# The z projection moved into the scan, the other projections as products of hi and lo parts, the convolution as one product

### What is the reference?

```python
zxbcdt = hidden_states @ W_in.T              # 512 -> 1024 + 128 + 128 + 1024 + 128
z, x, Bm, Cm, dtl = jnp.split(zxbcdt, splits, axis=-1)
dt_full = dtl @ W_dt.T + b_dt
delta = jax.nn.softplus(dt_full + b_dt)
x = jnp.repeat(x.transpose(0, 2, 1).reshape(b, NXB, D_STATE, l), REP, axis=1).reshape(b, D_INNER, l)
x = conv(x, conv_w)                          # causal, 4 taps, each of the 1024 channels by itself
x = jax.nn.silu(x + conv_b[None, :, None])
def step(state, inp):                        # over the 1024 tokens, 16 states for each channel
    u, dlt, Bs, Cs = inp
    dA = jnp.exp(dlt.reshape(b, NC, DPG)[..., None] * A_g)
    du = (dlt * u).reshape(b, NC, DPG)
    state = dA * state + du[..., None] * Bs[:, :, None, :]
    y = jnp.einsum('bgdn,bgn->bgd', state, Cs).reshape(b, D_INNER)
    return (state, y)
y = y + x.transpose(0, 2, 1) * D_param
y = y * jax.nn.silu(z)
return y @ W_out.T
```

### Which lines change?

- z is no longer projected in `project_in`, nor written as silu(z). The transposed normalised x is written to DRAM (`s_ys`), the scan stage loads it once, and in each group TensorE computes the z of the next group in two halves of 512 tokens: four float32 products each, one after each of the states 1 to 4 and 8 to 11. ScalarE reads the halves after the exponentials of states 6 and 12 (tanh and a multiplication by 0.5), GpSimd finishes silu(z) after its inputs of states 13 and 14.
- To free a PSUM bank for z, the decay has three banks of 512 instead of four: the two decays in flight share the middle one, and each exponential is issued as two halves.
- The other products with W_in (dt, x, B and the eight tiles of C) are made of hi and lo parts in float32r with `exact_product`: three products of parts for each of the four slices of 128 rows, 12 in all. Weights and x are split by ScalarE (copy), and VectorE or GpSimd (subtraction).
- The convolution and the repetition are one product per tile: x is written to DRAM, read back as 4 taps x 16 rows of shifted x, and multiplied by a 64-row matrix of the taps. The softplus is rearranged.

```diff
@@ project_in @@
         def _(sp):
...
+                s.hold(sp, t_read, Z + (g + 1) * KD + NT)
+                sp.dma_start(cols(xn_T, tok, CH), xT[:, :, :]).then_inc(xT_out, 16)
...
+                sp.dma_start(x_rows[:, bass.ds(at + HALO, CH)], dtl_x[:, 1, :]).then_inc(xr_out, 16)
...
+                for half in range(2):
+                    for j in range(D_CONV):
+                        src = x_rows[half * (P // 2):(half + 1) * (P // 2), bass.ds(at + j, CH)]
+                        first = half * TAPS + j * D_STATE
+                        sp.dma_start(x4[first:first + D_STATE, :, :], src.rearrange("(c k) t -> k c t", k=D_STATE)).then_inc(x4_in, 16)
...
-                for c in range(NC_T):
-
-                    s.hold(sp, a_read, Z + g * A_JOBS + J_Z + c + NA + 1)
-                    sp.dma_start(a["s_z"][c, :, bass.ds(tok, CH)], z[:, c % 2, :]).then_inc(z_out[c % 2], 16)
...
         def _(pe):
...
                 def project(dst, m):
-                    for k in range(KD):
-                        last = nc.tensor.matmul(dst, w_in[:, k, m * P:(m + 1) * P], xnT[:, ch, k, :],
-                                                start=(k == 0), stop=(k == KD - 1))
-                    return last
+                    c = slice(m * P, (m + 1) * P)
+                    return exact_product(nc, dst, [(w_hi[:, k, c], w_lo[:, k, c]) for k in range(KD)],
+                                         [(xT_hi[:, ch, k, :], xT_lo[:, ch, k, :]) for k in range(KD)])
...
-                for c in range(NC_T):
-                    nc.tensor.matmul(slot_a(J_XR + c), rep[:, c, :], dtl_x[:, 1, :],
-                                     start=True, stop=True).then_inc(a_full, 1)
...
-                for c in range(NC_T):
-                    project(slot_a(J_Z + c), M_Z + c).then_inc(a_full, 1)
...
+                pe.wait_ge(x4_in, Z + (g + 1) * 2 * D_CONV * 16)
+                for c in range(NC_T):
+                    r = slice(c // HC * TAPS, (c // HC + 1) * TAPS)
+                    nc.tensor.matmul(slot_a(J_U + c), tapsT[r, c % HC, :], x4[r, c % HC, :],
+                                     start=True, stop=True).then_inc(a_full, 1)
...
         def _(dve):
...
-                    for j in range(D_CONV):
-                        step = (g * NC_T + c) * D_CONV + j
-                        if j == 0:
-                            nc.vector.tensor_scalar(conv[:, c, :], xr[:, c, 0:CH], cw[:, c, 0:1], None,
-                                                    ALU.mult).then_inc(conv_step, 1)
-                        else:
...
@@ selective_scan @@
+    Z_PE, Z_ACT, Z_POOL = ((1, 2, 3, 4), (8, 9, 10, 11)), (6, 12), (13, 14)
...
-        decay = s.ps("decay", [P, RD, L])
+        decay = s.ps("decay", [P, 3, 512])
+        ps_z = s.ps("ps_z", [P, 512])
...
         def _(act):
...
+            def gate(c, b, half):
+
+                G = c * B + b
+                t = slice(half * 512, half * 512 + 512)
+                act.wait_ge(z_full, Z + G * 2 + half + 1)
+
+                act.wait_ge(sz_ok, Z + G * 2)
+                act.wait_ge(fin_ok, Z + G - 1 + FIN)
+                nc.scalar.activation(sz[:, b, t], ps_z[:, :], ACT.Tanh, scale=0.5).then_inc(zt_ok, 1)
+                nc.scalar.mul(z[:, t], ps_z[:, :], 0.5).then_inc(z_read, 1)
...
                 for n in range(N):
-
-                    act.wait_ge(scan_ok, Z + g * N + n + 1 + R - RD)
-                    nc.scalar.activation(decay[:, n % RD, :], delta[:, b, :], ACT.Exp, scale=a_cur[:, b, n:n + 1]).then_inc(exp_ok, 1)
-
+                    odd = n % 2
+                    for alone, half in enumerate((odd, 1 - odd)):
+
+                        act.wait_ge(scan_ok, Z + g * N + n + R - 1 + alone)
+                        last = nc.scalar.activation(decay[:, odd + half, :], delta[:, b, half * 512:half * 512 + 512], ACT.Exp,
+                                                    scale=a_cur[:, b, n:n + 1])
+                    last.then_inc(exp_ok, 1)
+                    if n in Z_ACT and after:
+                        gate(*after, Z_ACT.index(n))
+
+            gate(0, 0, 0)
+            gate(0, 0, 1)
...
         def _(pool):
...
+                    nc.gpsimd.tensor_tensor(sz[:, b, :], sz[:, b, :], z[:, :], ALU.mult).then_inc(sz_ok, 1)
...
+                    nc.gpsimd.tensor_tensor(sz[:, b, :], sz[:, b, :], z[:, :], ALU.add).then_inc(sz_ok, 1)
...
         def _(pe):
...
+            def gate(c, b, half, k):
+
+                G = c * B + b
+                if k == 0:
+                    pe.wait_ge(z_read, Z + G * 2 + half)
+                    pe.wait_ge(wz_in, Z + (c + 1) * 16)
+                    pe.wait_ge(xT_in[b], Z + 32)
+                t = b * L + half * 512
+                last = nc.tensor.matmul(ps_z[:, :], w_z[:, k, :], xT[:, k, t:t + 512], start=(k == 0), stop=(k == KD - 1))
+                if k == KD - 1:
+                    last.then_inc(z_full, 1)
...
                     last.then_inc(sum_ok, 1)
+                    for half in range(2):
+                        if n in Z_PE[half] and after:
+                            gate(*after, half, Z_PE[half].index(n))
```

More of the change, by code:

```diff
@@ L134, in project_in @@
 def project_in(nc, a):
-    M_Z, M_C, M_DT, M_X, M_B = 0, NC_T, 2 * NC_T, 2 * NC_T + 1, 2 * NC_T + 2
+    M_C, M_DT, M_X, M_B = 0, NC_T, NC_T + 1, NC_T + 2
     NT, NV, NA = 2, 2, 4
-    T_JOBS, V_JOBS, A_JOBS = KD, NC_T + 1, 2 + 3 * NC_T
-    J_DT, J_XR, J_Z = 2, 2 + NC_T, 2 + 2 * NC_T
-    N_CONST = 6
+    T_JOBS, V_JOBS, A_JOBS = KD, NC_T + 1, 2 + 2 * NC_T
+    J_DT, J_U = 2, 2 + NC_T
+    HC = NC_T // 2
+    TAPS = D_CONV * D_STATE
+    N_CONST = 5
+    SP_STEPS = 5
     with Scope(nc, "proj") as s:
-        w_in = s.sb("w_in", [P, KD, (M_B + 1) * P])
+        w_hi = s.sb("w_hi", [P, KD, (M_B + 1) * P])
+        w_lo = s.sb("w_lo", [P, KD, (M_B + 1) * P])
         w_dt = s.sb("w_dt", [P, D_INNER])
         ident = s.sb("ident", [P, P])
-        rep = s.sb("rep", [P, NC_T, P])
         bdt = s.sb("bdt", [P, NC_T])
@@ L152, in project_in @@
         cb = s.sb("cb", [P, NC_T])
+        same = s.sb("same", [P, D_STATE])
+        taps = s.sb("taps", [P, HC, 2, D_CONV, D_STATE])
+        tapsT = s.sb("tapsT", [P, HC, P])
+        halo = s.sb("halo", [P, B, HALO])
         x = s.sb("x", [P, NCH, TT, D])
@@ L157, in project_in @@
         rstd = s.sb("rstd", [P, NCH, TT])
-        xnT = s.sb("xnT", [P, NCH, KD, CH])
+        xT = s.sb("xT", [P, KD, CH])
+        xT_hi = s.sb("xT_hi", [P, NCH, KD, CH])
+        xT_lo = s.sb("xT_lo", [P, NCH, KD, CH])
         dtl_x = s.sb("dtl_x", [P, 2, CH])
-        xr = s.sb("xr", [P, NC_T, HALO + CH])
-        conv = s.sb("conv", [P, NC_T, CH])
+        x4 = s.sb("x4", [P, HC, CH])
+        u = s.sb("u", [P, NC_T, CH])
         dt_x = s.sb("dt_x", [P, NC_T, CH])
@@ L179, in project_in @@
         x_in = s.sems("x_in", NCH)
[L180 to L183, removed]
+        t_full, t_read, t_hi_ok, t_lo_ok, v_full, v_read, a_full, a_read = (s.sem(n) for n in (
+            "t_full", "t_read", "t_hi_ok", "t_lo_ok", "v_full", "v_read", "a_full", "a_read"))
+        hi_ok, mid_ok, lo_ok, w_hi_ok, w_lo_ok = (s.sem(n) for n in ("hi_ok", "mid_ok", "lo_ok", "w_hi_ok", "w_lo_ok"))
+        bdt2_ok, halo_ok, same_ok, taps_ok, taps_full, tapsT_ok, u_ok = (s.sem(n) for n in (
+            "bdt2_ok", "halo_ok", "same_ok", "taps_ok", "taps_full", "tapsT_ok", "u_ok"))
         abs_ok, exp_ok, ln_ok, sp_step, delta_ok, du_ok = (s.sem(n) for n in (
             "abs_ok", "exp_ok", "ln_ok", "sp_step", "delta_ok", "du_ok"))
-        c_out, z_out = s.sems("c_out", 2), s.sems("z_out", 2)
-        w_ok = s.sems("w_ok", 3)
-        b_out, u_out, delta_out, du_out = (s.sem(n) for n in ("b_out", "u_out", "delta_out", "du_out"))
+        c_out = s.sems("c_out", 2)
+        w_in = s.sems("w_in", 2)
+        b_out, u_out, delta_out, du_out, xT_out, xr_out, x4_in, halo_out = (s.sem(n) for n in (
+            "b_out", "u_out", "delta_out", "du_out", "xT_out", "xr_out", "x4_in", "halo_out"))
         block = s.block()
-        SP_STEPS = 4
+        PIECES = (slice(M_DT * P, (M_B + 1) * P), slice(M_C * P, M_DT * P))
+        raw = (dt_e[:, 0:3, :].rearrange("p c t -> p (c t)").rearrange("p (k n) -> p k n", k=KD),
+               dt_l[:, :, :].rearrange("p c t -> p (c t)").rearrange("p (k n) -> p k n", k=KD))
+        x_rows = a["s_xs"][0:P * 5, :].rearrange("(p x) d -> p (x d)", x=5)
+        xn_T = a["s_ys"][0:T, :].rearrange("(k p x) d -> k p (x d)", k=KD, p=P)
+        ROW = HALO + L
         @block.sync
@@ L194, in _ @@
             sp.dma_start(x[:, 0, :, :], rows(a["x"], 0, CH)).then_inc(x_in[0], 16)
-            for dst, name in ((ident[:, :], "c_ident"), (w_dt[:, :], "w_dt"), (rep[:, :, :], "c_rep"),
+            w_cols = a["w_in"].rearrange("(k p) n -> p k n", p=P)
+            sp.dma_start(raw[0], w_cols[:, :, 2 * D_INNER:]).then_inc(w_in[0], 16)
+            for dst, name in ((ident[:, :], "c_ident"), (w_dt[:, :], "w_dt"),
```

(165 more changed lines are left out.)

38 lines of the change are left out of this document (22 added, 16 removed).

### What did one profiled run look like?

One profiled execution on the slowest core, in us unless ns is written; L12 is line 12 of the kernel. 1 busy time (PEld: TensorE's weight loads), 2 busy tenths in 40 slices (PEclk: granted clock), 3 DMA queues, 4 the chain that ended last, 5 costly groups with the idle time before them and its releaser, 6 DMA issues. The chain is left out here.

```text
span 3062.2 us, 31725 instructions
## 1 busy us (share of the span) xinstructions
PE 2290.1 (75%) x9729; PEld 1348.7 (44%) x9729; DVE 1845.0 (60%) x2341; ACT 999.6 (33%) x1451; POOL 973.7 (32%) x550
## 2 busy tenths in 40 slices
PE   7999656666666666758099779699997799169992
PEld 3444222222222222237066357445454577159991
DVE  4777689999999999966500053366663511334443
ACT  3544332333332333231121021145554211046661
POOL 1111266666666666610400010100000021324435
PEclk9999889998998999889599989689998799579996
DMA  3443477765765774634610154554442611468777
GB/s 142 158 158 144 163 240 205 224 188 188 226 203 165 227 225 154 215 142 165 245 53 24 59 197 171 169 155 146 156 146 83 222 42 43 159 231 279 282 262 253
DMA packets 245272, 528.90 MB, mean 173 GB/s; under 512 B 22725, under 2 KB 77141, under 8 KB 244533
## 3 DMA queue, kind: packets, MB, share of 16 engines
q1 hardware_dynamic: 233028, 486.23, 47.9%
q0 software_dynamic: 12144, 41.43, 3.6%
HBM read 367.75 MB, written 159.57 MB: 172 GB/s over the span
## 5 line engine op out<-in xcount | busy, mean ns | idle before, releaser
L596 POOL TENSOR_TENSOR scan_inp<-scan_du,scan_b_bc 128x1024 f32<-128x1024 f32 x256 | 600.7, 2350 | 374.8 <-DVE scan_h L611 315.4
L611 DVE TENSOR_TENSOR_SCAN scan_h<-scan_decay,scan_inp 128x1024 f32<-128x1024 f32 x256 | 582.9, 2282 | 36.6 <-POOL scan_inp L596 36.2
L673 PE MATMUL scan_ps_y<-scan_hc,scan_ident 128*128 128x512 f32 x1024 | 514.1, 626 | 75.8 <-DVE scan_y L623 75.8
L582 ACT ACTIVATE scan_decay<-scan_delta,scan_a_cur 128x1024 f32<-128x1024 f32 x256 | 286.1, 1118 | 640.1 <-DVE scan_h L611 640.1
L655 PE MATMUL scan_ps_c<-scan_cs,scan_sel 96*128 96x512 bf16 x512 | 161.2, 398 | 269.4 <-DVE scan_hc L635 236.4
L635 DVE TENSOR_TENSOR scan_hc<-scan_h,scan_ps_c 128x1024 f32<-128x1024 f32 x256 | 306.9, 1199 | 46.9 <-PE scan_ps_c L655 46.9
L673 PEld LDWEIGHTS scan_ps_y<-scan_hc,scan_ident 128*128 128x128 f32 x1024 | 203.5, 201 | 256.8 <-issue 137.5
L655 PEld LDWEIGHTS scan_ps_c<-scan_cs,scan_sel 96*128 96x128 bf16 x512 | 34.4, 100 | 478.2 <-DVE scan_hc L635 421.4
L1539 ACT ACTIVATE att_p<-att_ps_s 128x512 f32<-128x512 f32 (+3 forms) x384 | 172.9, 491 | 174.6 <-PE att_ps_s L1460 112.2
L2345 DVE TENSOR_TENSOR moe_wgu_lo<-moe_wgu,moe_wgu_hi 128x1024 fp32r<-128x1024 f32 x62 | 73.2, 1222 | 208.3 <-ACT moe_wgu_hi L2270 208.3
L1566 DVE CUSTOM_DVE_ANT_0 att_junk<-att_ps_a,att_mask 128x128 f32<-128x128 f32 (+3 forms) x256 | 120.3, 486 | 90.6 <-PE att_ps_a L1437 90.1
(11 more groups left out here) (300 smaller groups left out, 4519.7 us busy)
## 6 DMA issues: line engine op xcount, KB each, us to landing
scan_b_bc<-s_b SPq DMA_DIRECT2D x256, 512.0 KB, 10.5
s_xs<-att_zeros POOLq DMA_DIRECT2D x31, 512.0 KB, 7.0
moe_xs<-s_xs SPq DMA_DIRECT2D x31, 512.0 KB, 5.4
moe_wgu<-in_wg SPq DMA_DIRECT2D x31, 512.0 KB, 3.8
moe_wgu<-in_wu SPq DMA_DIRECT2D x31, 512.0 KB, 4.7
moe_wd<-in_wd SPq DMA_DIRECT2D x31, 512.0 KB, 4.8
s_ys<-moe_y SPq DMA_DIRECT2D x31, 512.0 KB, 5.3
scan_cs<-s_c SPq DMA_DIRECT2D x48, 256.0 KB, 15.6
```

Of the source, the lines that this page charges most:

```text
L582: nc.scalar.activation(decay[:, n % RD, :], delta[:, b, :], ACT.Exp, scale=a_cur[:, b, n:n + 1]).then_inc(exp_ok, 1)
L596: nc.gpsimd.tensor_tensor(inp[:, n % R, :], du[:, b, :], b_bc[:, k, :], ALU.mult).then_inc(inp_ok, 1)
L611: nc.vector.tensor_tensor_scan(h[:, n % NH_, :], decay[:, n % RD, :], inp[:, n % R, :], 0.0, ALU.mult, ALU.add).then_inc(scan_ok, 1)
L673: last = nc.tensor.matmul(ps_y[:, half * 512:half * 512 + 512], ident[:, :], hc[:, n % R, half * 512:half * 512 + 512], start=(n == 0), st ...
```

### How fast was the old version?

| | before |
|---|---|
| median of three runs | 3064.61 us |
| the profiled execution's own time | 3063.97 us |
| its span in the profile | 3062.2 us |
| TensorE busy | 2290.1 us (75%) |
| VectorE busy | 1845.0 us (60%) |
| ScalarE busy | 999.6 us (33%) |
| GpSimd busy | 973.7 us (32%) |
| mean granted TensorE clock | 0.897 of full speed |
| DMA | 528.90 MB, mean 173 GB/s |

### What was expected?

The prediction took VectorE to pace the scan and TensorE to bound the projection. From 3065 us, 123 more for the scan and 75 less for the projection gave 3113 us; it predicted 3110 us, range 3040 to 3165.

### Faster or slower?

Slower: a run takes 4.8% more time than it did.

The changed kernel takes 3209.56 us (median of four runs, 3206.28 to 3210.93) against 3064.79 us for the kernel before on the same chip: a ratio of 1.0476, with a 95% interval of 1.0459 to 1.0494, so 145 us slower. The traces split these 145 us (their spans, 3209.1 and 3062.2 us, differ by 147). The first scan operation starts at 363.6 us (before: 396.7), and the last one at 1470.6 us (before: 1326.8). The stages ahead of the scan became 33 us shorter, and the scan became 177 us longer. Everything behind the scan begins 144 to 147 us later and is otherwise the same within 3 us.

The account below looks back on a forecast made before the run.

Parts of the forecast that it names:

- GpSimd's gate operations: In the scan: the prediction has no term for GpSimd's two operations that finish silu(z), so no cost was counted.
- waits that were to be hidden: In the scan: some 20 us were to come back from waits now hidden.
- the projection's gain: In the projection: 144 us less TensorE work in four chunks, of which 75 us were counted as saved.
- ScalarE's two reads of z per group: In the scan: ScalarE's in-order waits for TensorE's z lose 2.4 and 5.8 us per group, 120 us in 15 groups.
- The shared third bank: In the scan: the PSUM bank shared by two decays delays each group's second scan by 0.7 us, 11 us in all.
- The first gate: At the start of the scan: the first gate delays the start by 12 us.
- the premise that TensorE bounds the stage: In the projection: TensorE sets the pace, with z at 28 us per chunk and the other products 8 us less.

### Why was the prediction wrong?

The prediction was 3110 us, within 3040 to 3165; measured were 3209.56 us. It had the direction and the main cause, and its sum was 100 us short. The main cause of the 145 us is that ScalarE, in program order, waited for slices of z that TensorE could not have finished yet and so held back the exponential that VectorE's scan needed next: with only these reads moved to later states (and GpSimd's gate operations out of the way) the kernel took 130.7 us less. The 100 us are missing in three other steps above all: GpSimd's gate operations, put at nothing (33 to 35 us), waits that were to be hidden and were not (20), and the projection's gain (28). Point by point:

- *ScalarE's two reads of z per group hold back the exponential that VectorE needs; 2.4 and 5.8 us in each of 15 groups, 120 us.* This is the main cause of the 145 us, and it is shown. In the trace of the changed kernel VectorE waits about 3.1 and 5.74 us per group for ScalarE. With GpSimd's gate operations out of the way, moving nothing but the two reads, from after states 6 and 12 to after states 8 and 15, took the kernel from 3174.06 to 3043.38 us, 130.7 us; one state later instead of two and three gave 3091.8 us, and the 5.74 us wait fell by 3.31 us, which is one state. The mechanism was right, and the term 11 us too small.
- *The shared third bank delays each group's second scan by 0.7 us, 11 us.* It was up to 0.92 us, 14 us in all; this is read from the trace, and no run varied the bank.
- *Some 20 us come back from waits that the stalls hide.* This step failed: nothing came back. The multiplication's wait for TensorE's spread, 46.9 us before, was 50.2 us after. VectorE's other wait in the stage, 36 us, lay ahead of the first scan, not in the scan.
- *GpSimd's two operations behind its inputs of states 13 and 14 cost nothing.* The prediction did not count them, and this step failed too. They wait for ScalarE's second read (13.05 us in one group), take 2.35 us each, and put GpSimd's next inputs late, so that VectorE waited 17.0 us for inputs in the scan. Moved behind the inputs of states 1 and 3 of their own group, with all else the same, they gave back 35.5 us (3209.56 to 3174.06); 17 of them are those waits for the input and 7.5 VectorE's waits for the spread. In the traces the scan itself became 33 us shorter.
- *The first gate delays the scan's start by 12 us.* From the end of the projection to the first scan it took 32.4 us after (331.2 to 363.6) and 18.6 before (378.1 to 396.7): 14 us more. By the trace about 3 of these are the later arrival of the scan stage's constants (18.2 instead of 15.0 us after the projection's end), and 11 lie behind that, where the gate stands; no run varied it.
- *The projection gives 75 of its 144 us.* It gave 47 (its stage ended at 331.2 instead of 378.1). This term, which was set and not added up from rows, was the third that failed, and with it the premise that TensorE bounds the stage. TensorE's busy time there fell from 333 to 217 us, but TensorE no longer set the pace: it waited 40.1 us for x's lo part, which GpSimd subtracts while VectorE does the softplus, at 4.1 us for each of four subtractions. With that subtraction on VectorE the wait was 4.4 us, but the scan began only 9.7 us earlier, as other waits took its place. What else keeps a chunk of 512 tokens at 75 us (70 in that run, 85 before) is not settled. The granted TensorE clock in the stage was 0.98 before, 0.83 after and 0.83 in that run; what this cost was not separated.

The terms as the traces have them, from the first to the last scan operation: 127.5 us for ScalarE's reads (1074.0 to 946.5), 33.0 for GpSimd's place (1107.0 to 1074.0), 14 for the bank and 2 that no row explains (946.5 against 930.1 before), together 177. With 14 for the start, -47 for the projection and 3 behind the scan this makes 147 us, the difference of the spans; the medians differ by 145.

That VectorE stands still for a slice of z, which it doesn't need for another group, is a matter of one in-order stream. The Trainium skill, PSUM — Partial Sum Buffer, section "Engine vs sequencer instructions", says that "ScalarE/VectorE/GpSimdE queues are strict FIFO"; the trace agrees, as ScalarE idled 6.97 us at the read while the next exponential's first half had its bank free.

### What carries over to other kernels?

Work that is moved into a loop's idle engine time costs nothing only if its inputs are ready when its place in the engine's stream comes: count, from the loop's own period, when the producer will be done, and put the consumer behind that point with room to spare. Here the kernel was 145 us slower than before with the work in one place, and with nothing but the places of ScalarE's and GpSimd's gate operations changed it took 3043.38 us, 21 us less than the kernel before; in the scan ScalarE waited 168.7 us for z in the first case and not at all in the second. When an engine is taken off the pace of a stage, look for the next chains, its helpers' above all, before the whole saving is counted.

### What did the runs show of the hardware?

GpSimd and VectorE slowed each other in the projection. In the changed kernel's timeline, GpSimd's four subtractions run beside VectorE's softplus:

```profile
84.66 16.31 POOL L272 TENSOR_TENSOR proj_xT_lo<-proj_xT,proj_xT_hi 128x512 fp32r<-128x512 f32 x4
```

```profile
89.08 5.37 DVE L506 SCALAR_TENSOR_TENSOR proj_dt_l<-proj_dt_l,proj_dt_e 128x4096 f32<-128x4096 f32 x1
94.48 5.37 DVE L509 SCALAR_TENSOR_TENSOR proj_dt_l<-proj_dt_x,proj_dt_l 128x4096 f32<-128x4096 f32 x1
```

With the subtractions on VectorE, its softplus operations are shorter:

```profile
90.69 4.42 DVE L506 SCALAR_TENSOR_TENSOR proj_dt_l<-proj_dt_l,proj_dt_e 128x4096 f32<-128x4096 f32 x1
95.15 4.42 DVE L509 SCALAR_TENSOR_TENSOR proj_dt_l<-proj_dt_x,proj_dt_l 128x4096 f32<-128x4096 f32 x1
```

A subtraction took 4.1 us there and 1.26 us at its shortest, and a softplus operation 5.37 instead of 4.42 us; in the last chunk of the changed kernel, where no subtraction runs beside them, they took 4.42 us too. In the scan, GpSimd's multiplication took 2350 ns before and 2352 ns after beside VectorE operations with one input in PSUM; the first two, which ran while VectorE stood idle, took 4.64 us together. The Trainium skill, SBUF — State Buffer, section "Who interferes with whom", says that a VectorE instruction with two SBUF inputs contends with a GpSimd instruction that reads SBUF, and that one with at most one does not (outside its 2-port modes); both parts agree with these rows.

A long wait also left TensorE slow behind it. In the changed kernel, after an idle stretch of 5.96 us, the four passes of the summing product took 3.62 us:

```profile
700.67 1.04 PE L772 MATMUL scan_ps_c<-scan_cs,scan_sel 96*128 96x512 bf16 x2 [5.96 <-DVE scan_hc L752]
...
701.50 3.62 PE L808 MATMUL scan_ps_y<-scan_hc,scan_ident 128*128 128x512 f32 x4
...
705.52 1.88 PE L808 MATMUL scan_ps_y<-scan_hc,scan_ident 128*128 128x512 f32 x4
```

The granted clock from 700.6 to 705.2 us was 0.50, TensorE's lower level of 1.2 GHz; from 705.2 to 713.2 us it was 1.00, and the summing product took 1.88 us. Over the scan the granted clock was 0.92 before, 0.84 after, and 0.91 with the reads after states 8 and 15: it followed the waits. The lower clock in the scan was in the main an effect and not the cause, as 0.91 came back with all the 256 added passes in place.
